# One block of value products a group instead of two, in a transformer block whose work is laid out by tables of beats

### What is the reference?

```python
x = layer_norm(hidden_states, ln1_g, ln1_b)
q, k, v = jnp.split(x @ c_attn_w + c_attn_b, 3, axis=-1)
a = _attn_core(split_heads(q), split_heads(k), split_heads(v), causal_bool=True)
hidden_states = merge_heads(a) @ attn_proj_w + attn_proj_b + hidden_states
x = layer_norm(hidden_states, lnx_g, lnx_b)
q = x @ q_attn_w + q_attn_b
k, v = jnp.split(encoder_hidden_states @ x_kv_w + x_kv_b, 2, axis=-1)
a = _attn_core(split_heads(q), split_heads(k), split_heads(v), extra_bias=scorer_logits, tril_diag2_additive=True)
hidden_states = hidden_states + merge_heads(a) @ x_proj_w + x_proj_b
x = layer_norm(hidden_states, ln2_g, ln2_b)
h = jax.nn.gelu(x @ fc_w + fc_b, approximate=True)
return hidden_states + (h @ mlp_proj_w + mlp_proj_b)
```

### Which lines change?

The value product of a group is made for all four key blocks at beat 5 of the next group. No dense product is made in halves any more, and the code for halves is gone. All tables of beats are new: the usual two of the slots X and Y, and those of the first and last entries. The arithmetic, the tiles and the buffers stay.

```diff
-PV_AT, ON_AT, MT_AFTER = {4: (0, 1), 7: (2, 3)}, 10, 2
+PV_AT, ON_AT, MT_AFTER = {5: (0, 1, 2, 3)}, 10, 2
...
 PLAN = {
-    "X": """0:ma.3 1:m.3 3:L1 3:ov2.0 6:v2.0 8:dq2.1< 8:dk2.1< 10:v2.1 11:ta2.0 12:ta2.1 13:t1.0 14:p2.0 15:t1.1
-            17:p2.1 19:oq1.0 20:q1.0 23:k1.0 25:q1.1 26:t2.0 28:t2.1 29:k1.1 30:f.0 31:R2 31:dq1.0 35:f.1 36:f.2
-            36:u.0 36:u.1 36:u.2 37:of.3 38:G.0 38:f.3 39:y.0 39:u.3 39:of.4 39:dk1.0 40:f.4 40:R3 41:f.5 42:u.4
-            44:u.5 45:G.1 46:y.1 46:G.2 46:f.6""",
-    "Y": """0:dR 2:u.6 3:y.2 4:R1 5:dk1.1 6:f.7 6:v1.0 8:u.7 10:v1.1 10:G.3 12:ta1.0 13:tc.0 15:tc.1 15:ta1.1 17:y.3
-            17:dq1.1 18:p1.0 18:p1.1 19:k2.0 21:k2.1 24:ma.0 24:m.0 25:tx.0 26:tx.1 30:oq2.0 30:q2.0 30:dk2.0
-            33:q2.1 36:ma.1 40:dq2.0 41:m.1 43:ma.2 45:m.2""",
+    "X": """0:ma.3 2:L1 3:m.3 6:v2.0 9:dq2.1< 10:v2.1 10:ta2.0 12:dk2.1< 12:ta2.1 14:t1.0 14:p2.0 14:p2.1 15:t1.1
+            22:q1.0 22:q1.1 25:k1.0 27:k1.1 28:t2.0 30:dq1.0 30:t2.1 31:R3 35:f.0 37:u.0 37:f.1 38:R2 38:u.1 39:f.2
+            39:f.3 39:G.0 40:u.2 41:u.3 41:y.0 42:G.1 43:f.4 43:u.4 44:f.5 45:u.5 45:dk1.0 45:y.1 45:G.2 46:f.6""",
+    "Y": """2:u.6 3:f.7 4:dR 4:y.2 6:u.7 7:v1.0 11:v1.1 11:G.3 12:R1 12:dk1.1 13:tc.0 14:tc.1 15:ta1.0 16:ta1.1
+            16:dq1.1 17:y.3 19:k2.0 19:p1.0 21:p1.1 23:k2.1 25:ma.0 26:m.0 27:tx.0 30:dk2.0 33:tx.1 35:q2.0 35:q2.1
+            37:ma.1 40:m.1 43:ma.2 45:m.2 47:dq2.0""",
 }
 UNUSUAL = {
...
 }
...
-HALVES = ("q1", "k1", "q2", "k2", "v1", "v2", "p1", "p2", "f")
-OFFSET.update({"o" + name: OFFSET[name] for name in HALVES})
...
-                    halves = range(2)
-                    bank = (BEFORE[like] + k) % 2
+                    bank = (BEFORE[like] + k) % 2 if name == "m" else claim()
+                    recent.append(item)
+                    k += 1
                     d = dense[:, bank, :]
-                    if name[0] == "o":
-                        name, halves = name[1:], range(1)
-                    else:
-                        if opened:
-                            assert opened.pop() == (name, part, b)
-                            halves = range(1, 2)
-                        elif name != "m":
-                            claim()
-                        recent.append(item)
-                        k += 1
```

More of the change, by code:

```diff
@@ L104 @@
+    "Y": """2:u.6 3:f.7 4:dR 4:y.2 6:u.7 7:v1.0 11:v1.1 11:G.3 12:R1 12:dk1.1 13:tc.0 14:tc.1 15:ta1.0 16:ta1.1
+            16:dq1.1 17:y.3 19:k2.0 19:p1.0 21:p1.1 23:k2.1 25:ma.0 26:m.0 27:tx.0 30:dk2.0 33:tx.1 35:q2.0 35:q2.1
+            37:ma.1 40:m.1 43:ma.2 45:m.2 47:dq2.0""",
 }
 UNUSUAL = {
[L106 to L109, removed]
+    ("Y", -1): """6:dq1.1 21:dk1.1 21:v1.0 22:L1> 22:v1.1 23:t1.0> 24:t1.1> 30:dC> 36:q1.0> 39:q1.1> 46:k1.0> 46:k1.1>
+            46:dq1.0> 46:dk1.0>""",
@@ L110 @@
+    ("X", 0): """0:v1.0 1:v1.1 4:dR 6:tc.0 8:tc.1 12:dk1.1 25:k2.0 26:dq1.1 27:k2.1 36:dk2.0 38:R1""",
     ("Y", 0): """""",
[L111 to L127, removed]
+    ("X", 1): """0:dk2.1< 5:L1 7:v2.0 9:v2.1 13:dF< 13:ta1.0< 14:ta1.1< 14:t1.0 16:p1.0< 16:p1.1< 18:t1.1 19:tx.0<
+            21:tx.1< 21:q2.0< 21:q2.1< 23:dP< 23:k1.0 24:k1.1 24:R2 25:dq2.0< 28:dq2.1< 35:q1.0 36:dk1.0 38:q1.1
+            47:dq1.0""",
@@ new lines @@
+    ("X", NB - 1): """0:ma.3 4:m.3 7:v2.0 10:v2.1 11:dq2.1< 12:ta2.0 13:ta2.1 15:p2.0 16:p2.1 17:tc.0 18:dk2.1< 19:tc.1
+            23:t2.0 27:k2.0 28:t2.1 29:R3 31:f.0 31:k2.1 32:u.0 33:dk2.0 33:f.1 35:f.2 35:u.1 36:f.3 37:G.0 38:f.4
+            38:u.2 38:R2 39:u.3 39:f.5 39:y.0 40:u.4 40:G.1 42:u.5 44:G.2 44:y.1 45:f.6""",
+    ("Y", NB - 1): """0:y.2 3:u.6 3:f.7 3:u.7 5:G.3 6:dR 6:y.3 7:v2.0> 9:R1 10:v2.1> 12:ta1.0 12:ta1.1 12:p1.0 14:p1.1
+            16:dk2.1 20:tx.0 20:tx.1 21:q2.0 21:q2.1 24:dq2.0 24:ma.0 28:dq2.1 29:m.0 31:ma.1 33:m.1 34:ma.2 37:m.2""",
@@ new lines @@
+    ("X", NB): """21:ma.3 42:m.3""",
+    ("Y", NB): """12:ta2.0 12:ta2.1 14:p2.0 15:p2.1 23:t2.0 27:t2.1 30:R3 31:f.0 32:R2 32:f.1 33:u.0 33:f.2 33:u.1 33:u.2
+            33:G.0 34:f.3 35:f.4 35:u.3 37:f.5 38:y.0 39:G.1 39:f.6 40:u.4 40:y.1 40:u.5 42:u.6 43:G.2 43:f.7 43:y.2""",
+    ("X", NB + 1): """0:ma.0< 0:u.7< 3:G.3< 4:y.3< 7:m.0< 7:ma.1< 9:m.1< 10:ta2.0 11:ma.2< 11:m.2< 11:ta2.1 12:ma.3 12:m.3
+            13:p2.0 16:p2.1 17:t2.0 17:t2.1 17:f.0 17:f.1 17:u.0 17:u.1 17:f.2 17:G.0 17:u.2 17:f.3 17:y.0 17:u.3
+            17:G.1 17:y.1 17:f.4 17:f.5 17:u.4 17:u.5 17:G.2 17:f.6 19:y.2 19:u.6 20:R3 23:f.7 31:u.7""",
@@ L128 @@
+    ("Y", NB + 1): """0:ma.0 0:G.3 0:y.3 1:m.0 2:ma.1 2:m.1 5:ma.2 6:m.2 27:ma.3 31:m.3""",
 }
@@ L217, in is_dense @@
 def is_dense(name):
-    return name[0] != "o" and name not in ("M", "S", "PV", "R1", "R2", "R3", "L1", "u", "G", "y", "ma", "dR",
-                                           "dq1", "dk1", "dq2", "dk2", "dC", "dF", "dP")
+    return name not in ("M", "S", "PV", "R1", "R2", "R3", "L1", "u", "G", "y", "ma", "dR", "dq1", "dk1", "dq2", "dk2", "dC", "dF", "dP")
 STARTED, BEFORE, _count = {}, {}, {}
@@ L556, in turn, with by_feature @@
                 return last
-            def by_feature(dst, w, at, src, some):
-                for c in some:
+            def by_feature(dst, w, at, src):
+                for c in range(HC):
                     last = pe.matmul(dst, w[:, c, at:at + P], src[:, c, :], start=(c == 0), stop=(c == HC - 1))
@@ L573, in body @@
                 recent = [x_ for x_ in items(like - 1, i - 1) if is_dense(x_[0])] if like > FIRST else []
-                opened = []
                 def claim():
@@ L653, in body @@
                         by_token(dense[:, bank, 0:H], inner, mlp_w, 0, part, range(FC // 2), FC)
-                    if name[0] == "o":
-                        opened.append((name[1:], part, b))
-                        claim()
-                    elif not is_dense(name):
+                    if not is_dense(name):
                         continue
-                    halves = range(2)
-                    bank = (BEFORE[like] + k) % 2
+                    bank = (BEFORE[like] + k) % 2 if name == "m" else claim()
+                    recent.append(item)
+                    k += 1
                     d = dense[:, bank, :]
-                    if name[0] == "o":
-                        name, halves = name[1:], range(1)
-                    else:
-                        if opened:
-                            assert opened.pop() == (name, part, b)
-                            halves = range(1, 2)
-                        elif name != "m":
-                            claim()
-                        recent.append(item)
-                        k += 1
                     if name == "MT":
@@ L690, in body @@
                         pe.wait_ge(turned["t1"], (b + 1) * HC)
-                        last = by_feature(d, qkv_w, (name == "k1") * H + part * P, feat_a, halves)
+                        last = by_feature(d, qkv_w, (name == "k1") * H + part * P, feat_a)
                     elif name == "q2":
                         pe.wait_ge(turned["tx"], (b + 1) * HC)
-                        last = by_feature(d, q2_w, part * P, feat_b, halves)
+                        last = by_feature(d, q2_w, part * P, feat_b)
                     elif name == "k2":
                         pe.wait_ge(turned["tc"], (b + 1) * HC)
-                        last = by_feature(d, kv2_w, part * P, feat_a, halves)
+                        last = by_feature(d, kv2_w, part * P, feat_a)
                     elif name in ("v1", "v2"):
@@ L700, in body @@
                         w, c0 = (qkv_w, 2 * H) if name == "v1" else (kv2_w, H)
-                        for t in halves:
+                        for t in range(2):
                             last = by_token(d[:, t * H:(t + 1) * H], feat_a, w, c0, 2 * part + t)
@@ L711, in body @@
                         pe.wait_ge(turned["t2"], (b + 1) * HC)
-                        last = by_feature(d, fc_w, part * P, feat_b, halves)
+                        last = by_feature(d, fc_w, part * P, feat_b)
                     else:
@@ L715, in body @@
                         last = by_token(d[:, 0:H], inner, mlp_w, 0, part, range(FC // 2, FC), FC)
-                    if 1 in halves:
-                        last.then_inc(dense_made, 1)
+                    last.then_inc(dense_made, 1)
                 if like == FIRST:
```

### What did one profiled run look like?

One profiled execution on the slowest core, in us unless ns is written; L12 is line 12 of the kernel. 1 busy time (PEld: TensorE's weight loads), 2 busy tenths in 40 slices (PEclk: granted clock), 3 DMA queues, 4 the chain that ended last, 5 costly groups with the idle time before them and its releaser, 6 DMA issues.

```text
span 1118.6 us, 20170 instructions
## 1 busy us (share of the span) xinstructions
PE 1033.0 (92%) x7104; PEld 628.3 (56%) x7104; DVE 774.7 (69%) x1898; ACT 607.1 (54%) x1154; POOL 446.2 (40%) x818
## 2 busy tenths in 40 slices
PE   5469898999999999999999999999999999898977
PEld 2234545565476646675476646675476645564545
DVE  3377757787886778767886778767886777565413
ACT  2036545565754576545755567545755575456523
POOL 5224354446442454535443454435443343324120
PEclk9689998999999999999999999999999999999989
DMA  5984656443734544424724543424724411500000
GB/s 172 122 127 72 152 85 99 77 57 54 103 62 59 82 58 79 72 47 55 105 55 67 82 58 75 68 50 60 106 49 72 64 38 54 73 11 2 15 5 19
DMA packets 58007, 77.28 MB, mean 69 GB/s; under 512 B 11813, under 2 KB 32373, under 8 KB 57846
## 3 DMA queue, kind: packets, MB, share of 16 engines
q1 hardware_dynamic: 57908, 76.00, 42.0%
HBM read 17.45 MB, written 4.19 MB: 19 GB/s over the span
## 4 chain that ended last, share of the span: by engine, by line
PE 70%; DVE 9%; ACT 8%; DMA 4%; issue 4%; SPq 2%; POOL 2%; DVEq 0%; ACTq 0%; POOLq 0%
PE dense L567 18%; PE dense L561 17%; PE pv_out L643 11%; PE scores L629 10%; PE max_scores L609 6%; DVE row_max L860 4%; PE max_scores L612 4%; PE dense L555 3%; ACT probs L749 2%; DMA q_stack<-parts_q 2%; DMA q_stack<-max_rows 2%; SPq L526 2%; ACT inner L775 1%; PE dense L678 1%; DVE rest_k L893 1%
## 5 line engine op out<-in xcount | busy, mean ns | idle before, releaser
L749 ACT ACTIVATE probs<-scores 128x512 f32<-128x512 f32 (+3 forms) x768 | 383.7, 532 | 274.1 <-PE scores L629 270.3
L860 DVE TENSOR_REDUCE row_max<-max_scores 128x1 f32<-128x512 f32 (+6 forms) x1024 | 444.7, 482 | 106.3 <-PE max_scores L612 105.3
L1028 POOL TENSOR_SCALAR_AFFINE_SELECT probs<-probs 128x256 f32<-128x256 f32 x512 | 216.7, 444 | 404.2 <-ACT probs L749 402.9
L629 PE MATMUL scores<-q_stack,k_stack 101*128 101x512 bf16 (+6 forms) x1024 | 267.5, 302 | 21.2 <-ACT probs L749 10.5
L609 PE MATMUL max_scores<-k_stack,q_stack 99*128 99x384 bf16 (+5 forms) x768 | 212.9, 278 | 20.0 <-DVE row_max L860 14.7
L612 PE MATMUL max_scores<-k_stack,q_stack 127*128 127x128 bf16 (+2 forms) x1024 | 184.4, 221 | 0.0
L643 PE MATMUL pv_out<-probs,v_ones 128*32 128x512 f32 (+6 forms) x2048 | 167.3, 444 | 0.0
L609 PEld LDWEIGHTS max_scores<-k_stack,q_stack 99*128 99x128 bf16 x768 | 74.9, 97 | 100.9 <-issue 51.7
L612 PEld LDWEIGHTS max_scores<-k_stack,q_stack 127*128 127x128 bf16 x1024 | 91.5, 99 | 68.1 <-issue 41.3
L561 PE MATMUL dense<-feat_b,fc_w 128*128 128x512 f32 x256 | 126.7, 613 | 2.7 <-ACT feat_b L758 1.5
L629 PEld LDWEIGHTS scores<-q_stack,k_stack 101*128 101x128 bf16 x1024 | 88.5, 97 | 67.3 <-ACT probs L749 27.8
(11 more groups left out here) (86 smaller groups left out, 1153.7 us busy)
## 6 DMA issues: line engine op xcount, KB each, us to landing
q_stack<-parts_q SPq DMA_DIRECT2D x192, 128.0 KB
k_stack<-parts_k SPq DMA_DIRECT2D x192, 128.0 KB, 5.4
x_in<-in_x SPq DMA_DIRECT2D x8, 512.0 KB, 5.5
x_in<-in_ctx SPq DMA_DIRECT2D x8, 512.0 KB, 8.5
hidden<-in_x SPq DMA_DIRECT2D x8, 512.0 KB, 4.5
out_y<-hidden SPq DMA_DIRECT2D x32, 128.0 KB, 1.7
k_stack<-inner SPq DMA_DIRECT2D x6, 208.0 KB
q_stack<-max_rows SPq DMA_DIRECT2D x64, 8.0 KB
```

Of the source, the lines that this page charges most:

```text
L629: last = pe.matmul(scores[:, part % EXP_BANKS, c0:c0 + w], keys[0:KALL, head, kb * P:(kb + 1) * P], queries[0:KALL, head, q0:T], start=Tru ...
L749: nc.scalar.activation(probs[:, head % (2 * GH), c0:c0 + w], scores[:, part % EXP_BANKS, 0:w], ACT.Exp, scale=SCALE).then_inc(exp_done, 1)
L860: last = nc.vector.tensor_reduce(row_max[:, g % 2, c:c + 1], max_scores[:, part % MAX_BANKS, c0:c0 + W[q]], AX.X, ALU.max)
L1028: nc.gpsimd.affine_select(out=v, in_=v, compare_op=ALU.is_ge, fill=0.0, base=q0 - kb * P + LAST[at.kind], pattern=[[0, 2], [1, P]], channe ...
```

### How long did it take before?

| what | before |
|---|---|
| median of three runs | 1122.12 us (1120.16 to 1122.63) |
| the profiled execution | 1120.36 us, span 1118.6 us |
| TensorE matmuls busy | 1033.0 us, 92% of the span |
| VectorE busy | 774.7 us, 69% |
| ScalarE busy | 607.1 us, 54% |
| GpSimd busy | 446.2 us, 40% |
| share of TensorE in the chain of work that ended last | 70% |
| value product (line 643) on TensorE | 167.3 us busy, 2048 instructions |

### What was predicted before the run?

TensorE was taken as the bound; 0.25 us saved in each of 64 groups gives 16 us, from 1122 to 1106 us. With 0 to 2 us for halves and 2 to 3 us given back, it predicted 1108 us, range 1099 to 1118.

### What happened to the run time?

New time over old: 0.985, so faster.

The changed kernel takes 1104.51 us in the median of four runs (1101.95 to 1106.87), the kernel before 1122.26 us (four runs); the ratio is 0.985 with a 95% interval of 0.9834 to 0.9866. The profiled execution of the changed kernel is the slowest of its four (1106.87 us, span 1105.1 us, mean granted clock of TensorE 0.972); the fastest one, 1101.95 us, was granted 0.981. The two profiled spans therefore differ by 13.5 us, less than the two medians do (17.8 us).

What follows compares the result with a forecast made beforehand.

Steps and rivals of the forecast that it cites:

- TensorE sets the time: In a steady stretch of 125 us TensorE is busy for 123.99 us, so time taken off its stream comes off the end.
- a fixed cost of 0.25 us a block: One entry (0.10 us) and one exit (0.15 us) of the value product saved in each of 64 groups: 16 us.
- the half products are worth 0 to 2 us when they go: Removing the halves of dense products gains 0 to 2 us; no cost of them was found for the sum.
- waits give back 2 to 3 us: VectorE and ScalarE starting late behind a 2.4 us burst, and masks wanted two beats sooner, cost 2 to 3 us.
- the strongest way to the other side: Long burst and redrawn tables put VectorE behind; TensorE waits over 0.35 us a group, about 1129 us; chance of slower 0.09.
- start and tail come out at zero beyond their blocks: At the run's start and tail, whose tables change too, zero effect with an uncertainty of some 5 us.

### Why was the prediction right?

**The main cause.** The kernel became faster because TensorE enters and leaves the value product once a group of four heads and not twice, and because the new tables keep its waits from growing by as much. In a stretch of ten attentions (40 of the 64 groups) the trace gives 105.2 us for the value product with its entries before and 95.9 us after: 9.35 us, 0.234 us a group, or 15.0 us for all 64 groups, an estimate by that stretch. The measured gain is 1122.26 - 1104.51 = 17.8 us (ratio 0.985, 0.9834 to 0.9866). With the new tables kept and only the two blocks put back, the kernel took 1126.26 us, more than before. So the gain hangs on the single block.

**That TensorE sets the time, and a fixed cost of 0.25 us a block can be taken off: right.** The prediction read 0.10 us at the entry and 0.15 us at the exit from the starts of neighbouring products and multiplied by 64 groups; the stretch measured 0.095 us and 0.139 us, and it became 7.5 us shorter for the 9.35 us saved. Why a block costs this: with one product of 128 stationary columns in place of four of 32 (three of four heads left out, the same columns in time), the entry cost vanished, the exit shrank by 0.09 us, the weight loads began ahead of their products again, and the kernel took 1094.56 us. That kernel also issues a quarter of the value products, which was not taken apart, and 0.05 us a group stays without a cause. The Trainium skill states in TensorEngine Tiling (Array Packing), section Key Properties, that changing the tiling mode drains TensorE; the trace of the value product agrees in direction, at about 0.09 us for a way in and 0.09 us for a way out, a price that the page doesn't give.

**That the half products are worth 0 to 2 us when they go: wrong in sign in the old tables, and hidden in the result.** The prediction found no cost of a half to put into its sum, and for TensorE's stream that is right: in the trace a half takes about 0.87 us and a whole 1.73 us. It had no term for what the halves do to the waits. Taking them out of the old tables alone made the kernel 6 us slower, 1127.56 against 1121.39 us, mostly at the start, where TensorE waits longer for the row maxima (20.6 us over the run against 14.7 us), and at the end, where it waits longer for ScalarE (4.7 us against 1.7 us). In the changed kernel this can't be told from the effect of the new tables.

**That waits give back 2 to 3 us: the size was right, but by luck, for the new tables made it so.** Waits of TensorE (what the distances between the starts of its products exceed the shortest of their kind by) rose by 1.8 us in the ten attentions. No row gave the prediction's figure. What the prediction named as the strongest way to the other side, a long burst behind which VectorE and ScalarE fall behind, was real: with the old tables and one block the kernel took 1148.04 us, the fixed cost was saved just the same, and the waits rose by 27 us in the same stretch, nearly three times what was saved there; 19 us of that were scores that waited for ScalarE and products that waited for row maxima. The prediction counted the redrawn tables to the danger; they were the remedy. Together with the missing halves they make the whole difference between 1148 and 1104.5 us, though by themselves, with two blocks, they gain nothing. How a table loses time is seen with four dense products moved by two beats, onto the beat of the block, in the new tables: 1132.5 us. At one such place TensorE makes no scores for 4.1 us, VectorE stands idle for 3.46 us, and TensorE then waits for it. With the beats around the block cleared by hand in the old tables the waits for ScalarE and row maxima fell by 10 us, but waits for layer norms and transfers rose by more, and the kernel took 1169.04 us. Which items of the old tables cost the 27 us is open.

**That start and tail come out at zero beyond their blocks: borne out as far as the traces reach.** The profiled executions differ by 13.5 us: 3.0 us up to the fifth attention, 7.5 us in the ten after it and 3.1 us behind. The 24 groups outside the stretch would give 24 x 0.234 = 5.6 us by blocks alone, against 6.1 us. That sum hides parts that were not taken apart, the missing halves and the clock among them. The rest of the 17.8 us lies between executions: the profiled one of the changed kernel was its slowest, at a granted clock of 0.972, and the fastest at 0.981 was 4.9 us shorter. Against 18 later executions of the kernel before, with a median of 1121.39 us, the gain is 16.9 us.

### What carries over to other kernels?

Read the fixed price of a kind of product from the distances between starts, at two sizes and beside another neighbour, and look whether its weight load starts ahead; in this kernel the products of 32 stationary columns were cheaper in one block. A longer block left the engines that TensorE feeds without work (VectorE for 3.46 us at one place), so the work around it has to be laid out anew: here the same block was worth 1.5% with tables drawn up for it and cost 2.3% without. Test the two parts of such a change one by one, since here each alone was slower than the kernel before (1126.26 us with the tables alone, 1148.04 us with the block alone).

### What did the runs show of the hardware that was not expected?

Going from products of 128 stationary columns to four of 32 side by side and back cost TensorE about 0.09 us each way, against the kernel with one full-width product in their place (which has a quarter of the instructions). No weight load ran ahead there: the load before the block began with the block (both at 485.39 us), while at full width it began 0.06 us before it. Changes between bf16 scores and f32 products of 128 stationary columns show no such price: in the changed kernel it is at the shortest 0.165 us from a scores product of 386 columns to an f32 transpose, and 0.165 us to the next bf16 product.
